# Eight shared-expert tiles moved behind the last sorted tile in a decoder layer

## What was changed

The order of the 55 tiles becomes 8 shared, 39 sorted, 8 shared; `tile_of(n)` gives the shared tile of place `n`, or `None` for a sorted one. A token's two rows of `ys` are now neighbours (row `2 * token + choice`), and one DMA queue loads both; before, they lay 2048 rows apart, and the queues of SyncE and ScalarE loaded one each. DVE adds and takes the statistics of chunk 0 at the last tile and of chunk 1 one step later, of the others behind the loop. The lists of steps of the attention, on every engine, are in a new order; GpSimd's first six sends stand ahead of the loop.

```diff
-SHARED = NT
+SHARED = 8
+YSUM = 2
-FIRST = 14
+FIRST = 16
+UNITS = NT + TILES
+BETWEEN = (UNITS - 1, UNITS)
...
+        def tile_of(n):
+            if n < SHARED:
+                return n
+            return n - TILES if n >= SHARED + TILES else None
...
-            back = ys.rearrange("(k n p) d -> p k n d", k=TOPK, p=P)
+            back = ys.rearrange("(n p k) d -> p n k d", k=TOPK, p=P)
             for c, (i, n) in enumerate(CHUNKS):
-                load(yin[:, 0, i:i + n], back[:, 0, i:i + n, :], f"loaded_y0{c}")
+                load(yin[:, i:i + n], back[:, i:i + n], f"loaded_y{c}")
...
-            for k in range(XTILES):
-                act.wait_ge(s[f"sent{k}"], 16 * len(range(k, TILES, XTILES)))
-            back = ys.rearrange("(k n p) d -> p k n d", k=TOPK, p=P)
-            for c, (i, n) in enumerate(CHUNKS):
-                nc.scalar.dma_start(yin[:, 1, i:i + n], back[:, 1, i:i + n, :]).then_inc(s[f"loaded_y1{c}"], 16)
...
+            def add_choices(c):
+                i, n = CHUNKS[c]
+                st = Steps(dve, "n3_stat", n3_stats(c))
+                dve.wait_ge(s["acc_done"], i + n if i >= SHARED else SHARED)
+                dve.wait_ge(s[f"loaded_y{c}"], 16)
+                for k in range(TOPK):
+                    st.inc(v.tensor_tensor(acc[:, i:i + n], acc[:, i:i + n], yin[:, i:i + n, k], ALU.add))
+                    st.wait()
...
-            for n in range(FIRST, SHARED + TILES + 2):
+            for n in range(FIRST, UNITS + 2):
                 if SHARED <= n + 2 < SHARED + TILES:
                     low_rows(n + 2 - SHARED)
-                if n - 1 < SHARED + TILES:
+                if n - 1 < UNITS:
                     keep_hidT(n - 1)
-                if n < SHARED + TILES:
+                if n < UNITS:
                     make_hid(n)
-                if n - 2 < SHARED:
+                if tile_of(n - 2) is not None:
                     accumulate(n - 2)
-            for c in range(len(CHUNKS)):
+                for c, at in enumerate(BETWEEN):
+                    if n == at:
+                        add_choices(c)
+                        norm3(c)
+            for c in range(len(BETWEEN), len(CHUNKS)):
+                add_choices(c)
                 norm3(c)
```

More of the change, by code:

```diff
@@ L193, in decoder_kernel @@
         yt = probs2[:].rearrange("p s h k -> p (s h k)")[:, 0:XTILES * P].rearrange("p (k d) -> p k d", k=XTILES)
-        yin = probs1[:].rearrange("p q s h k -> p (q s h k)").rearrange("p (k n d) -> p k n d", k=TOPK, n=NT)
+        yin = probs1[:].rearrange("p q s h k -> p (q s h k)").rearrange("p (n k d) -> p n k d", k=TOPK, n=NT)
         yout = xT[:].rearrange("p (n d) -> p n d", n=NT)
@@ L216, in decoder_kernel @@
         names += [f"zeroed{b}" for b in range(B + 1)] + [f"{c}{k}" for c in ("loaded_t", "sent") for k in range(XTILES)]
-        names += [f"loaded_y{k}{c}" for k in range(TOPK) for c in range(len(CHUNKS))]
+        names += [f"loaded_y{c}" for c in range(len(CHUNKS))]
         names += [f"loaded_x{b}" for b in range(B)] + [f"loaded_w{k}" for k in range(NE)]
@@ L267, in n3_stats @@
         def n3_stats(c):
-            return sum(2 + 2 * n for _, n in CHUNKS[:c])
+            return sum(YSUM + 2 * n for _, n in CHUNKS[:c])
         @block.sync
@@ L593, in up @@
             def up(n):
-                j = n - SHARED
+                j, q = n - SHARED, tile_of(n)
                 if n < 2:
                     pe.wait_ge(*pairs.until[0])
-                if j < 0:
+                if q is not None:
                     pe.wait_ge(s["w_split"], 1)
-                    pe.wait_ge(s["x2l_done"], n // QT + 1)
-                    xh, xl = x2Th[:, n * P:(n + 1) * P], x2Tl[:, n * P:(n + 1) * P]
+                    pe.wait_ge(s["x2l_done"], q // QT + 1)
+                    xh, xl = x2Th[:, q * P:(q + 1) * P], x2Tl[:, q * P:(q + 1) * P]
                     e = slice(E, E + 1)
@@ L627, in down @@
                 pe.wait_ge(s["loaded_v"], 16)
-                if j <= 1:
-                    pe.wait_ge(s["acc_done"], n - 1)
-                else:
+                if n >= 2 and tile_of(n - 2) is not None:
+                    pe.wait_ge(s["acc_done"], tile_of(n - 2) + 1)
+                elif n >= 2:
                     pe.wait_ge(s["y_kept"], j - 1)
-                if j < 0:
+                if tile_of(n) is not None:
                     e = slice(E, E + 1)
@@ L639, in down @@
                 m.then_inc(s["down_ready"], 1)
[L641 to L665, removed]
@@ L666, in _ @@
-            turn_hid(7); up(9); down(6); turn_hid(8); up(10); down(7); down(8); turn_hid(9); turn_hid(10); up(11)
-            up(12); down(9); down(10); turn_hid(11); turn_hid(12); up(13); down(11)
-            for n in range(FIRST, SHARED + TILES + 2):
+            context_keys(); project(0); project(1); max_unit(0, 0); project_v(0); context_values(0); max_unit(0, 1)
+            max_unit(1, 0); project_v(1); turn_max(0); score_unit(0, 0); context_values(1); score_unit(0, 1)
+            project(2); max_unit(1, 1); values(0); max_unit(2, 0); project_v(2); turn_max(1); score_unit(1, 0)
@@ new lines, in _ @@
+            heads1(0); score_unit(1, 1); project(3); max_unit(2, 1); values(1); max_unit(3, 0); turn_x1(0)
+            turn_max(2); project_v(3); score_unit(2, 0); project_q2(0); heads1(1); score_unit(2, 1); project(4)
+            max_unit2(0); values(2); turn_x1(1); max_unit(3, 1); turn_max2(0); project_v(4); heads1(2); score_unit2(0)
+            project_q2(1); max_unit(4, 0); turn_max(3); values2(0); score_unit(3, 0); heads2(0); turn_x1(2)
+            max_unit2(1); turn_att2(0); project_q2(2); project_out(0); score_unit(3, 1); project(5); max_unit2(2)
@@ new lines, in _ @@
+            values(3); turn_max2(1); max_unit(4, 1); turn_x2(0); heads1(3); turn_max2(2); score_unit2(1); router(0)
+            project_v(5); max_unit(5, 0); values2(1); turn_x1(3); max_unit(5, 1); turn_max(4); heads2(1); rank(0)
+            score_unit(4, 0); turn_att2(1); project_q2(3); score_unit(4, 1); project_out(1); turn_max(5); max_unit2(3)
+            values(4); score_unit2(2); turn_x2(1); project_v(6); score_unit(5, 0); heads1(4); project(6)
+            score_unit(5, 1); router(1); values2(2); max_unit(6, 0); turn_max2(3); project(7); turn_x1(4)
@@ new lines, in _ @@
+            max_unit(6, 1); heads2(2); values(5); score_unit2(3); heads1(5); turn_att2(2); max_unit(7, 0); turn_max(6)
+            project_q2(4); rank(1); score_unit(6, 0); project_out(2); values2(3); score_unit(6, 1); heads2(3)
+            project_v(7); max_unit2(4); turn_att2(3); values(6); project_out(3); max_unit(7, 1); turn_x2(2)
+            turn_max2(4); router(2); turn_x1(5); score_unit2(4); rank(2); project_q2(5); heads1(6); turn_x2(3)
+            max_unit2(5); turn_max(7); router(3); values2(4); score_unit(7, 0); heads2(4); rank(3); score_unit(7, 1)
@@ new lines, in _ @@
+            turn_max2(5); turn_att2(4); turn_x1(6); project_out(4); score_unit2(5); values(7); project_q2(6)
+            heads1(7); values2(5); max_unit2(6); heads2(5); turn_x2(4); turn_x1(7); turn_att2(5); project_q2(7)
+            project_out(5); router(4); max_unit2(7); turn_max2(6); rank(4); turn_x2(5); score_unit2(6); router(5)
+            turn_max2(7); values2(6); rank(5); score_unit2(7); heads2(6); up(0); up(1); turn_att2(6); values2(7)
+            project_out(6); turn_hid(0); heads2(7); turn_hid(1); up(2); up(3); turn_att2(7); down(0); down(1)
@@ new lines, in _ @@
+            project_out(7); turn_hid(2); turn_hid(3); turn_x2(6); up(4); up(5); down(2); down(3); router(6)
+            turn_hid(4); turn_x2(7); up(6); turn_hid(5); rank(6); down(4); router(7); down(5); up(7); fetch(8)
+            turn_hid(6); rank(7); turn(0); turn(1); down(6); turn_hid(7); turn(2); up(8); fetch(9); down(7)
+            up(9); fetch(10); turn(3); turn_hid(8); turn(4); up(10); fetch(11); turn_hid(9); down(8); turn(5)
+            up(11); fetch(12); turn_hid(10); down(9); up(12); fetch(13); turn_hid(11); turn(6); up(13); fetch(14)
@@ L669, in _ @@
+            down(10); turn(7); turn(8); turn_hid(12); down(11); up(14); fetch(15); down(12); turn_hid(13); turn(9)
+            up(15); fetch(16); turn_hid(14); down(13)
+            for n in range(FIRST, UNITS + 2):
                 if SHARED <= n + 2 < SHARED + TILES:
                     turn(n + 2 - SHARED)
-                if n < SHARED + TILES:
+                if n < UNITS:
                     up(n)
@@ L779, in _ @@
             split_expert(0); split_expert(1); split_expert(2); split_expert(3); split_expert(4); split_expert(5)
[L780 to L787, removed]
+            split_expert(6); rstd1(0); split_expert(7); split_expert(8); residual1(0); set_ids(); rstd1(1)
+            residual1(1); rstd1(2); residual1(2); rstd2(0); low_part(0); rstd1(3); take_gap(0); residual1(3); weigh(0)
+            scatter(0); rstd2(1); low_part(1); rstd1(4); take_gap(1); weigh(1); residual1(4); rstd1(5); scatter(1)
```

(124 more changed lines are left out.)

## The computation

```python
x = _layernorm(x + _L0_attn_ref(x, ...))                    # 8 heads, low-rank q, k, v
x = _layernorm(x + _L0_xattn_ref(x, ctx_1024, ctx_1024, ...)) # 16 heads, 64 context rows, masked
x = _layernorm(x + _L0_ffn_ref(x, ...))

def _L0_ffn_ref(...):                        # 2048 tokens, 8 experts, 2 per token, 1 shared expert
    xf = x.reshape(-1, d)
    shared_out = (silu(xf @ sw1) * (xf @ sw3)) @ sw2
    logits = xf @ router_w.T + experts_bias
    rw, sel = top_k(logits, 2); rw = softmax(rw)
    moe_out = sum over the 2 chosen e of rw[e] * ((silu(xf @ w1[e]) * (xf @ w3[e])) @ w2[e])
    return moe_out + shared_out
```

## Where the time went without the edit

| | us |
|---|---|
| median of three runs | 312.57 (310.76 to 312.63) |
| profiled execution, its own time | 311.27 |
| profiled execution, span | 309.5 |
| TensorE busy | 236.0 (76% of the span) |
| DVE busy | 190.2 (61%) |
| ScalarE busy | 158.6 (51%) |
| GpSimd busy | 134.3 (43%) |
| TensorE's last matmul ends | 280.98 |

### Profiler output for the unedited kernel

How to read it: one execution, slowest core, us unless ns; L and a number is a source line. 1 busy time by engine, 2 the same in 40 slices (tenths; PEclk the granted TensorE clock), 3 DMA queues, 4 the chain that set the end, 5 groups by cost and what they waited for, 6 DMA issues and landing times.

```text
span 309.5 us, 6756 instructions
## 1 busy us (share of the span) xinstructions
PE 236.0 (76%) x2252; PEld 157.4 (51%) x2252; DVE 190.2 (61%) x596; ACT 158.6 (51%) x353; POOL 134.3 (43%) x220
## 2 busy tenths in 40 slices
PE   0876868797798789898896789959999999992000
PEld 0644334454454455544454456748788777771000
DVE  3494754669459817885545866887656565651570
ACT  1214774562944677347676455622455555551062
POOL 5003472121205854072166366563166565665281
PEclk9995997999999899999999979999999999998555
DMA  7799999700000000000010011231022232210922
GB/s 189 135 269 320 347 317 314 185 2 1 0 4 27 12 26 11 2 26 11 2 38 1 2 34 37 61 79 34 2 76 82 80 94 71 67 41 15 264 69 68
DMA packets 28545, 26.40 MB, mean 85 GB/s; under 512 B 3530, under 2 KB 25295, under 8 KB 28384
## 3 DMA queue, kind: packets, MB, share of 16 engines
q1 hardware_dynamic: 24112, 20.69, 24.7%
q0 software_dynamic: 2272, 4.24, 4.2%
q10 hardware_dynamic: 2128, 1.05, 1.4%
HBM read 11.70 MB, written 14.72 MB: 85 GB/s over the span
## 4 chain that ended last, share of the span: by engine, by line
PE 44%; DVE 16%; POOL 13%; ACT 11%; issue 10%; DMA 3%; ACTq 0%; POOLq 0%; SPq 0%; DVEq 0%
PE ps_pair L610 7%; PE ps_pair L637 5%; ACT probs L833 4%; DVE mx L1035 4%; PE ps_pair L427 4%; PE ps_misc L440 4%; PE ps_pair L619 3%; POOL ys L768 3%; PE ps_pair L516 3%; POOL xs L762 3%; PE ps_pair L495 2%; PE ps_pair L401 2%; ACT probs L844 2%; POOL rs L717 2%; PE ps_pair L424 1%
## 5 line engine op out<-in xcount | busy, mean ns | idle before, releaser
L768 POOL DMA_INDIRECT ys<-probs,xT x39 | 38.3, 981 | 33.1 <-issue 20.3
L1035 DVE TENSOR_REDUCE mx<-ps_pair 128x4 f32<-128x1024 f32 x32 | 38.0, 1214 | 20.0 <-PE ps_pair L401 20.0
L833 ACT ACTIVATE probs<-ps_pair 128x1024 f32<-128x1024 f32 x32 | 31.9, 1021 | 14.8 <-PE ps_pair L427 14.8
L762 POOL DMA_INDIRECT xs<-xrow,row x32 | 31.7, 992 | 15.9 <-issue 7.9
L637 PE MATMUL ps_pair<-w 128*128 (+1 forms) x220 | 34.5, 282 | 3.2 <-DVE w L1203 2.2
L637 PEld LDWEIGHTS ps_pair<-w 128*128 128x128 f32 x220 | 28.7, 191 | 4.9 <-DVE w L1203 4.0
L1052 DVE TENSOR_REDUCE mx<-ps_pair 128x16 f32<-128x1024 f32 x16 | 18.8, 1220 | 16.2 <-PE ps_pair L495 16.1
L915 ACT ACTIVATE w<-ps_pair 128x256 f32<-128x256 f32 x55 | 20.8, 380 | 13.1 <-PE ps_pair L610 13.1
L610 PE MATMUL ps_pair<-w13l,x2Th 128*128 (+1 forms) x55 | 25.9, 471 | 0.0
L1192 DVE TENSOR_TENSOR x2Tl<-ps_misc,x2Th 128x128 fp32r<-128x128 f32 x39 | 11.4, 292 | 23.5 <-ACT x2Th L800 23.5
L800 ACT ACTIVATE x2Th<-ps_misc 128x128 fp32r<-128x128 f32 (+1 forms) x47 | 13.9, 296 | 22.0 <-PE ps_pair L610 22.0
(11 more groups left out here) (165 smaller groups left out, 511.8 us busy)
## 6 DMA issues: line engine op xcount, KB each, us to landing
xs<-bd SPq DMA_DIRECT2D x8, 1040.0 KB, 14.3
xT<-xs SPq DMA_DIRECT2D x39, 65.0 KB, 1.8
xrow<-in_w SPq DMA_DIRECT2D x6, 256.0 KB, 5.6
w<-in_w SPq DMA_DIRECT2D x1, 1152.0 KB, 13.3
xT<-in_xT SPq DMA_DIRECT2D x8, 128.0 KB, 4.2
w<-in_w SPq DMA_DIRECT2D x3, 256.0 KB, 3.8
probs<-ys SPq DMA_DIRECT2D x3, 256.0 KB, 5.2
probs<-ys ACTq DMA_DIRECT2D x3, 256.0 KB, 5.8
```

The lines of the kernel that those rows point to most:

```text
L762: g.indirect_dma_start(xs[:, :], bass.IndirectOffsetOnAxis(row[:, b, k, qt:qt + 1], 0), xrow[:, b, k, qt, :], None)\
L768: g.indirect_dma_start(ys[:, :], bass.IndirectOffsetOnAxis(xt[:, k, D:D + 1].bitcast(I32), 0), yt[:, k], None, bounds_check=TOPK * B * S - ...
L833: a_(probs1[:, kt, 2 * z:2 * z + 2].rearrange("p s h q -> p (s h q)"), ps_pair[place["sc", b, kt][z]][:], ACT.Exp, scale=SCALE1).then_inc( ...
L1035: v.tensor_reduce(mx1[:, b % RING, qt, 2 * z:2 * z + 2].rearrange("p s h -> p (s h)"), ps_pair[place["mx", b, qt][z]][:].rearrange("p (h k ...
```

## Timing with the edit

The kernel now needs 8.3% less time.

The changed kernel takes 285.73 us (median of four runs, 284.59 to 286.71) where the one before, in runs beside it, takes 312.6: the ratio is 0.9174, with a 95% interval of 0.9129 to 0.9219.

A forecast was written before the change was run, and what follows sets the result against it. TensorE was taken to pace the expert stage, with nothing overlapping behind its last tile. The tail's 9 us saving, less half a microsecond, with zero for the attention's order, gave 304 us, between 299 and 308.5.

The forecast's parts named there:

- The new order of the attention moves no work away; I count it as zero, plus or minus 4 us.: Attention before the expert stage: reordering its steps removes no work, so its term is zero, plus or minus 4 us.
- The wait for the rows goes, 9 us in sum: Behind the last tile: DVE's 9.26 us wait for rows from DRAM goes; statistics end at 291.4 instead of 300.5 us.
- The half microsecond that was taken off for one queue instead of two: Row loads at the tail: one queue now brings both rows, so half a microsecond of the gain was taken off.
- The 55 tiles keep their cost: Expert stage: the change leaves the 55 tiles and their cost as they are, 1.57 us a tile.
- The sorted tiles start earlier and find their rows in time: Expert stage: sorted tiles start 12.6 us earlier; the last scatter, issued by 212.25 us, is needed only by the eighteenth.
- The way to the other side: Expert stage: TensorE waits for scatters, tables and the split of rows, costing 12 us, ending at 316; slower had chance 0.05.

## Review

### Why the prediction was wrong

The main cause of the outcome is the new order of the attention's steps. With that order alone, and the old tiles and tail, the kernel took 295.27 us against 312.1, 16.8 us less; with the tiles and the tail alone 299.52, 12.6 us less. The whole change took 285.73.

- **"The new order of the attention moves no work away; I count it as zero, plus or minus 4 us."** This step failed. It is true that no work goes: 1665 matmul instructions stand before the first expert product in both. But TensorE idled 40.0 of the first 185.0 us, and the order decides how much of that is filled: it idles 27.3 us after the change, and the first expert product starts at 170.5, 14.5 us earlier. The page had shown TensorE the busiest engine with a busy share of 76%; that isn't a stage bound by TensorE. Of the 40 us 10 lie in the first 20 us, and 9.3 are still there after the change, so the order had some 30 us to take. A term with that much room and an unknown sign needed a wide range, and a wide one downwards.
- **The wait for the rows goes, 9 us in sum.** Right in mechanism and size. The 9.26 us idle of DVE is gone, and from its last tile product to its last statistics it takes 11.96 us instead of 21.34, 9.4 us less; the forecast had 12.2 for this. Its margin was smaller than forecast, though: the rows of the first chunk were to land 2.4 us before DVE's last tile product, and landed 0.9 us before it (260.98 and 261.89), because a shared tile at the end takes 1.38 us and not the 1.57 of a sorted one that the forecast gave it. The half microsecond that was taken off for one queue instead of two wasn't needed. A chunk of 512 KB on one queue landed in 5.3 us, and half of it, 256 KB on each of two, in 5.2 and 5.8. The page "DMA: Bandwidth & Descriptors" of the Trainium skill says in "Issuing engines are not separate DMA queues" that transfers run on the same 16 DMA engines whichever engine starts them; these numbers agree. The layout of the rows changed with the queue, so the two aren't told apart.
- **The 55 tiles keep their cost.** Nearly. The expert stage up to DVE's last tile product became 2.8 us shorter. In their old place, among the last steps of the attention, the eight tiles that moved started 1.80 us apart (202.83 to 217.25), and TensorE waited 3.1 us for DVE there; at the end they start 1.37 us apart (250.37 to 259.93), which is 3.5 us less for eight. The eight that stay in front take 1.4 us more (19.26 instead of 17.82). What is left, 0.7 us, wasn't traced.
- **The sorted tiles start earlier and find their rows in time.** Right: with the tiles alone changed, 12.6 us went, so no new wait ate the gain.
- **The way to the other side**, TensorE waiting for scatters and tables at the start of the expert stage, did not come: in the 30 us from 170 us on, its longest wait is 0.83 us.

Why the order gains is shown in part. No single wait was found that carries it. Three row scatters of GpSimd, about 5 us each, stood in front of norm scales, two of them on the chain of waits; put behind those scales, they left the time where it was (ratio 1.001, 0.9973 to 1.0047). The Trainium skill, "Perfetto Trace Analysis", section "Tensor Engine Instruction (MATMUL, LD_WEIGHTS)", calls ScalarE, DVE and GpSimd strictly first in, first out. The trace of the kernel before agrees for GpSimd: the norm scale starts at 101.07, when the last of a scatter's four indirect DMAs has gone. With the scatters put off it started 2.9 us earlier, but the router's products behind it only 1.6 us, and one of the scatters put off stood on the chain later, together with the next one, from 175.77 to 185.8 us.

Nor is it a sum of local gains. The new order up to 60 us, then the old, gave 3.4 us; up to 110 us, 2.4; from 120 us on, none. And in the traces the first two kept next to nothing of their lead: by 180 us, TensorE was 0.1 and 1.0 us ahead of the kernel before. The new order up to 110 us had put TensorE 7.6 us of busy time ahead, and 5 of them went in the ten microseconds behind the seam, where the steps of one sequence's cross attention stood in a row and TensorE waited, 3.81 us at the longest, for the norm between them. What the new lists have there and the spliced ones lack is other sequences' work between the links of that chain. Which placements of the new lists carry the gain stays open; TensorE's lead over the kernel before is 5.8 us of busy time at 60 us, 9.6 at 110 and 9.1 at 170.

TensorE's clock isn't the main cause. With the same old lists the first expert product started at 185.0 us at a mean granted clock of 0.95 and at 184.8 at 0.94, though TensorE was busy 4.3 us longer in the second; with the same new lists at 170.5 at 0.97 and at 169.9 at 0.99. But it has a part: the last 53 matmul instructions ahead of the first expert product took 4.83 us in the kernel before, at a mean granted clock of 0.65, and 3.26 at 1.00 where the order was new up to 60 or up to 110 us only and the lists at this place were the same. That is 1.6 of the 14.5 us, and most of what these two partial orders win in their traces.

### What to carry to other kernels

Before a term of a sum is set to zero because it "only reorders", read the idle time of the busiest engine in that stretch: it is the room that an order has, and here it was 40 of 185 us, 10 of them at the start, where no order reached them. A lead in busy time at some point of a pipelined schedule isn't a gain yet; it may be a dependent chain put off, and shows as a gain only if that chain still finds other work between its links. Count instructions beside busy time: with the new order up to 60 us, TensorE was 3 us ahead in busy time at 140 us and had done the same 1195 matmul instructions as before. A wait on the chain of waits isn't worth its length merely because it stands there: putting off three scatters of 5 us, two of them on the chain, changed nothing, and one of them stood on the chain again further on.

### What the runs showed of the hardware

With the new order up to 110 us and the old one behind, TensorE's granted clock was 0.62 of 2.4 GHz, a mean of the levels 1.2 and 2.4 GHz, over the ten microseconds from 110 us on, with 5.94 us idle, after 0.98 up to there. The idle time of a stretch alone doesn't tell its clock: in the same execution the clock was 1.00 from 170 to 180 us, with 3.37 us idle, and 0.83 from 20 to 30 us, with 2.97 us idle.

What a slower clock costs depends on the waits. Unexpected was how little it costs in a stage full of them: with the same lists, 4.3 us more busy time of TensorE (149.26 instead of 144.98) came with a first expert product 0.2 us earlier, because the idle time was shorter by as much (35.5 instead of 40.0 us). Without waits it costs all of it: the same 53 matmul instructions, with no idle time, took 4.83 us at a clock of 0.65 and 3.26 at 1.00.
